# Last expert stage of a two-layer network: GpSimd makes the norm shifts, the down products go by expert, the last layer norm of batch two runs in halves

### What does this kernel compute?

```python
def _L1_ffn_ref(h, router_w, rn_g, rn_b, w1, ln_g, ln_b, w2, on_g, on_b):
    ...
    h_norm = layer_norm(h, rn_g, rn_b)
    g = jax.nn.softmax(jnp.einsum('bsd,ed->bse', h_norm, router_w), axis=-1)
    top2_w, top2_idx = jax.lax.top_k(g, 2)
    top2_w = top2_w / (jnp.sum(top2_w, axis=-1, keepdims=True) + EPS_GATE)
    hid = jnp.einsum('bsd,edh->bseh', h, w1)
    hid = jax.nn.relu(layer_norm(hid, ln_g, ln_b))
    expert_out = jnp.einsum('bseh,ehd->bsed', hid, w2)
    idx = jnp.broadcast_to(top2_idx[..., None], top2_idx.shape + (D,))
    top2_out = jnp.take_along_axis(expert_out, idx, axis=-2)
    out = jnp.sum(top2_out * top2_w[..., None], axis=-2)
    return layer_norm(out, on_g, on_b)
...
    x = x + _L1_ffn_ref(_layernorm(x, axis=-1), L1_ffn_router_w, ...)
```

### Which lines change?

GpSimd makes the shift itself: VectorE leaves the negated mean, and GpSimd multiplies it by the root behind the root. The fourth chunk's hidden values go to banks 4 and 5, the later chunks' banks change with it, the transpose of the second batch's input goes to bank 0, and the router's products and the filler products beside them to bank 1. Hidden products, norms, router and softmax are put in another order. Batch one's down products go by expert as well, the first three of them ahead of batch two's turns or among them, and each expert's output has a bank. The last layer norm runs in three parts: batch one, then the two halves of batch two; each part is stored by itself.

```diff
-        HB = (0, 2, 6)
+        HB = (0, 2, 6, 4, 2, 6, 0, 2)
+        LAST_PARTS = ((0, CB), (CB, CB + 2), (CB + 2, NT))
+        CMB_BANK = ((6, 7, 0, 1), (2, 3, 6, 7))
...
                 pe.wait_ge(s("xnT"), 2 * 5 + c // CB + 1)
-                if c >= 3:
+                if c == 3:
+                    pe.wait_ge(s("x_up"), NT * 5)
+                elif c in (4, 5):
                     pe.wait_ge(s("f_hn"), F_DONE(c - 2))
+                elif c == 6:
+                    pe.wait_ge(s("fsub"), 1)
+                elif c == 7:
+                    pe.wait_ge(s("f_hn"), F_DONE(5))
                 for v in range(2):
-                    i = mm(ps[:, HB[c % 3] + v, :], xnchunk(c), w1_sb[:, v * 512:(v + 1) * 512], start=True, stop=True)
+                    i = mm(ps[:, HB[c] + v, :], xnchunk(c), w1_sb[:, v * 512:(v + 1) * 512], start=True, stop=True)
                 i.then_inc(s("f_h_ps"), 1)
+
+            def f_router(cs):
+
+                for c in cs:
+                    pe.wait_ge(s("xnT"), 2 * 5 + c // CB + 1)
+                    i = mm(ps[:, 1, c * FE:(c + 1) * FE], xnchunk(c), rwgb[:, 0:FE], start=True, stop=True)
+                i.then_inc(s("fl_ps"), 1)
+
+            def keep_warm_beside(n):
+
+                for _ in range(n):
+                    mm(ps[:, 1, P:512], const16[:, 0:P], const16[:, P:512], start=True, stop=True)
 
...
-            def f_down(c):
-
-                pe.wait_ge(s("f_hT"), 8)
...
+            def f_expert(b, e, js, bank):
+
+                for j in js:
                     for v in range(2):
-                        i = mm(ps[:, 6 + c % 2, e * P:(e + 1) * P], hidT[0][:, 2 * e + v, c * P:(c + 1) * P],
+                        i = mm(ps[:, bank, j * P:(j + 1) * P], hidT[b][:, 2 * e + v, j * P:(j + 1) * P],
                                w2_sb[:, (2 * e + v) * P:(2 * e + v + 1) * P], start=(v == 0), stop=(v == 1))
                 i.then_inc(s("f_o_ps"), 1)
 
-            def f_expert(e):
+            def f_expert_first(e):
+
+                pe.wait_ge(s("f_hT"), 2 * e + 2)
+                pe.wait_ge(s("f_hn"), F_DONE(6 if e < 2 else 7))
+                f_expert(0, e, range(CB), CMB_BANK[0][e])
+
+            def f_expert_second(e):
 
                 pe.wait_ge(s("f_hT"), 8 + 2 * e + 2)
-                for j in range(CB):
-                    for v in range(2):
-                        i = mm(ps[:, e, j * P:(j + 1) * P], hidT[1][:, 2 * e + v, j * P:(j + 1) * P],
-                               w2_sb[:, (2 * e + v) * P:(2 * e + v + 1) * P], start=(v == 0), stop=(v == 1))
-                i.then_inc(s("f_oe_ps"), 1)
+                if e == 2:
+                    pe.wait_ge(s("f_cmb"), 1)
+                if e < FE - 1:
+                    f_expert(1, e, range(CB), CMB_BANK[1][e])
+                else:
+                    pe.wait_ge(s("f_cmb"), 2)
+                    f_expert(1, e, range(0, 2), CMB_BANK[1][e])
+                    pe.wait_ge(s("f_cmb"), 3)
+                    f_expert(1, e, range(2, CB), CMB_BANK[0][2])
 
...
             output_half(1, 1)
             f_hidden(1)
             f_hidden(2)
-            keep_warm(2, 5)
             f_hidden(3)
-            turn_batch(5, 1, 5)
-            keep_warm(4, 4)
+            pe.wait_ge(s("f_hn"), F_DONE(1))
             pe.wait_ge(s("rwgb"), 2)
-            pe.wait_ge(s("xnT"), 2 * 5 + 2)
-            for c in range(NT):
-                mm(ps[:, 4, c * FE:(c + 1) * FE], xnchunk(c), rwgb[:, 0:FE], start=True, stop=True)
-            mm(ps[:, 4, NT * FE:(NT + 1) * FE], ones, rwgb[:, FE:2 * FE], start=True, stop=True).then_inc(s("fl_ps"), 1)
-            keep_warm(4, 5)
+            mm(ps[:, 1, NT * FE:(NT + 1) * FE], ones, rwgb[:, FE:2 * FE], start=True, stop=True)
+            f_router(range(CB))
+            keep_warm_beside(3)
+            turn_batch(5, 1, 0)
+            keep_warm_beside(10)
             f_hidden(4)
-            keep_warm(8, 5)
+            f_router(range(CB, NT))
+            f_hidden(5)
             f_turn(0, range(2))
-            f_hidden(5)
+            f_hidden(6)
             f_turn(0, range(2, 4))
-            f_hidden(6)
+            f_hidden(7)
             f_turn(0, range(4, 6))
-            f_hidden(7)
+            f_expert_first(0)
+            f_expert_first(1)
             f_turn(0, range(6, 8))
-            pe.wait_ge(s("f_hn"), F_DONE(6))
-            keep_warm(4, 6)
-            f_down(0)
-            f_down(1)
-            pe.wait_ge(s("f_hn"), F_DONE(7))
-            keep_warm(4, 0)
+            f_expert_first(2)
             f_turn(1, range(2))
-            f_down(2)
+            f_expert_first(3)
             f_turn(1, range(2, 4))
-            f_down(3)
-            f_turn(1, range(4, 5))
-            f_expert(0)
-            f_turn(1, range(5, 6))
-            f_expert(1)
+            f_expert_second(0)
+            f_turn(1, range(4, 6))
+            f_expert_second(1)
             f_turn(1, range(6, 8))
-            f_expert(2)
-            f_expert(3)
+            f_expert_second(2)
+            f_expert_second(3)
...
             f_norm(0)
             f_norm(1)
-            copy_batch(5, 1, 5)
+            copy_batch(5, 1, 0)
             f_norm(2)
             f_norm(3)
             act.wait_ge(s("fsub"), 1)
             A(fsm[:, :, :], fsm[:, :, :], ACT.Exp).then_inc(s("fexp"), 1)
+            f_norm(4)
             for q in range(4):
                 f_relu(0, q)
-            f_norm(4)
+            f_norm(5)
             f_relu(0, 4)
+            f_norm(6)
             f_relu(0, 5)
-            f_norm(5)
+            f_norm(7)
             f_relu(0, 6)
             f_relu(0, 7)
-            f_norm(6)
-            f_norm(7)
             for q in range(8):
                 f_relu(1, q)
 
...
+                V.tensor_scalar(fnm[:, c, :], fmv[:, c, :, 0], -1.0, None, ALU.mult)
                 V.tensor_scalar(fve[:, c, :], fmv[:, c, :, 1], 1e-5, None, ALU.add).then_inc(s("f_ve"), 1)
 
-            def f_shift(c):
-
-                dve.wait_ge(s("f_rs"), c + 1)
-                V.scalar_tensor_tensor(out=fnm[:, c, :], in0=fmv[:, c, :, 0], scalar=-1.0, in1=frs[:, c, :],
-                                       op0=ALU.mult, op1=ALU.mult).then_inc(s("f_st"), 1)
-
...
+            def f_combine(n, b, e, js, bank):
+
+                dve.wait_ge(s("f_o_ps"), n)
+                if e:
+                    dve.wait_ge(s("f_cmb"), FE * b + e)
+                for j in js:
+                    c, src = CB * b + j, ps[:, bank, j * P:(j + 1) * P]
                     if e == 0:
                         i = V.tensor_scalar(otm[:, c, :], src, fw[:, c, 0:1], None, ALU.mult)
                     else:
                         i = V.scalar_tensor_tensor(out=otm[:, c, :], in0=src, scalar=fw[:, c, e:e + 1], in1=otm[:, c, :],
                                                    op0=ALU.mult, op1=ALU.add)
...
+                i.then_inc(s("f_cmb"), 1)
+
+            def last_stats(n):
+
+                c0, c1 = LAST_PARTS[n]
+                dve.wait_ge(s("f_cmb"), (FE, 2 * FE, 2 * FE + 1)[n])
+                for c in range(c0, c1):
+                    i = V.bn_stats(st[:, c, :], otm[:, c, :])
+                link(i)
+                for c in range(c0, c1):
+                    i = V.bn_aggr(mv[:, c, :], st[:, c, :])
+                link(i)
+                V.tensor_scalar(veps[:, c0:c1], mv[:, c0:c1, 1], 1e-5, None, ALU.add).then_inc(s("veps"), 1)
+
+            def last_norm(n):
+
+                c0, c1 = LAST_PARTS[n]
+                dve.wait_ge(s("rstd"), 2 * 6 + n + 1)
+                for c in range(c0, c1):
+                    i = V.tensor_scalar(otm[:, c, :], otm[:, c, :], mv[:, c, 0:1], rstd[:, c:c + 1], ALU.subtract, ALU.mult)
+                link(i)
+                part = otm[:, c0:c1, :]
+                link(V.tensor_tensor(part, part, row("on_g").unsqueeze(1).broadcast_to([P, c1 - c0, D]), ALU.mult))
+                dve.wait_ge(s("xb"), 6 + c0 // CB + 1)
+                V.tensor_tensor(part, part, x_tm[:, c0:c1, :], ALU.add).then_inc(s("final"), 1)
+
+            f_stats(0)
+            add_output(1)
+            ln_stats(5, 1)
+            f_stats(1)
+            ln_norm(5, 1)
+            link(V.tensor_tensor(f2[:, :], rstd[:, :], rstd[:, :], ALU.mult))
+            link(V.tensor_tensor(f2[:, :], f2[:, :], mv[:, :, 1], ALU.mult))
+            V.tensor_scalar(f2[:, :], f2[:, :], 1e-5, None, ALU.add).then_inc(s("f_v2"), 1)
+            f_stats(2)
+            f_stats(3)
+            f_stats(4)
+            dve.wait_ge(s("fl_ps"), 2)
+            dve.wait_ge(s("f_r2"), 1)
...
+            V.tensor_tensor(fsm[:, :, :], lg[:, :, :], f1[:, :].unsqueeze(2).broadcast_to([P, NT, FE]),
+                            ALU.subtract).then_inc(s("fsub"), 1)
+            f_stats(5)
+            dve.wait_ge(s("fexp"), 1)
...
+            f_stats(6)
+            f_stats(7)
+            rank_of(fsm[:, :, :], FE, fw[:, :, :], before4, rank_parts[0], rank_parts[1])
...
```

(127 more changed lines are left out.)

### What does the profiler show before the change?

One profiled execution on the slowest core, in us unless ns is written; L12 is line 12 of the kernel. 1 busy time (PEld: TensorE's weight loads), 2 busy tenths in 40 slices (PEclk: granted clock), 3 DMA queues, 4 the chain that ended last, 5 costly groups with the idle time before them and its releaser, 6 DMA issues.

```text
span 378.3 us, 5666 instructions
## 1 busy us (share of the span) xinstructions
PE 339.2 (90%) x2132; PEld 200.1 (53%) x2132; DVE 264.8 (70%) x687; ACT 147.2 (39%) x291; POOL 63.5 (17%) x72
## 2 busy tenths in 40 slices
PE   8878868969999999999999989999999999798990
PEld 2644656636663443454458655556535334365880
DVE  5489966897748445867975565887784258867585
ACT  1587650304521645244410234113315440559530
POOL 5206435000015200110000110000130001522311
PEclk9999998999999999999999999999999999899996
DMA  7710000000001000000000030000000000000000
GB/s 217 260 58 3 0 0 2 0 0 2 0 2 29 2 0 3 0 2 0 1 0 2 2 112 2 0 3 2 2 0 0 2 2 1 0 1 3 2 28 28
DMA packets 5214, 7.25 MB, mean 19 GB/s; under 512 B 1347, under 2 KB 4035, under 8 KB 5059
## 3 DMA queue, kind: packets, MB, share of 16 engines
q1 hardware_dynamic: 5187, 6.89, 5.6%
HBM read 6.36 MB, written 0.52 MB: 18 GB/s over the span
## 4 chain that ended last, share of the span: by engine, by line
PE 56%; DVE 18%; issue 4%; ACT 2%; POOL 1%; POOLq 0%; DVEq 0%; ACTq 0%
PE ps L621 4%; PE ps L774 4%; PE ps L776 4%; PE ps L799 4%; PE ps L602 3%; PE ps L867 3%; PE ps L327 3%; PE ps L634 3%; PE ps L638 2%; PE ps L891 2%; DVE fst L1829 2%; PE ps L538 2%; PE ps L988 2%; DVE st L1404 2%; DVE mxp L1558 2%
## 5 line engine op out<-in xcount | busy, mean ns | idle before, releaser
L327 PE MATMUL ps<-half 128*128 128x512 bf16 x188 | 50.8, 401 | 1.3 <-POOL xnT L1981 1.1
L1471 DVE TENSOR_REDUCE Mx<-ps 128x4 f32<-128x1024 f32 x32 | 37.3, 1217 | 10.5 <-PE ps L454 10.5
L1947 POOL TENSOR_TENSOR rstd<-veps,half 128x4 f32<-128x4 f32 x12 | 12.3, 1026 | 191.9 <-DVE veps L1409 173.7
L1558 DVE TENSOR_REDUCE mxp<-ps 128x8 f32<-128x616 f32 x32 | 24.7, 796 | 13.5 <-PE ps L602 13.5
L327 PEld LDWEIGHTS ps<-half 128*128 128x128 bf16 x188 | 19.2, 107 | 25.3 <-issue 11.2
L1080 ACT ACTIVATE xnT<-ps 128x512 f32<-128x512 f32 x12 | 7.2, 597 | 52.7 <-PE ps L333 52.7
L454 PE MATMUL ps<-bd,Qp 128*128 128x512 f32 x64 | 22.2, 440 | 3.0 <-DVE Mx L1471 2.0
L602 PE MATMUL ps<-Kbd,Qh_f 32*128 32x308 f32 x128 | 22.1, 456 | 0.8 <-DVE mxp L1558 0.6
L621 PE MATMUL ps<-Qh_f,Kbd 32*103 32x512 f32 x96 | 22.3, 624 | 0.3
L1776 DVE TENSOR_TENSOR big<-ps,Wtab 128x512 f32<-128x512 f32 x32 | 19.8, 681 | 1.2 <-PE ps L867 1.2
L1264 ACT ACTIVATE aux<-ps 103x512 f32<-103x512 f32 x32 | 16.8, 598 | 9.1 <-PE ps L622 9.1
(11 more groups left out here) (337 smaller groups left out, 723.0 us busy)
## 6 DMA issues: line engine op xcount, KB each, us to landing
wm_sb<-wm_dram SPq DMA_DIRECT2D x1, 1728.0 KB, 7.4
wm_sb<-w_dram SPq DMA_DIRECT2D x2, 512.0 KB, 4.1
cst<-consts_dram SPq DMA_DIRECT2D x1, 576.0 KB, 6.7
x_tm<-x_dram SPq DMA_DIRECT2D x2, 256.0 KB, 3.2
rowsb<-rows_dram SPq DMA_DIRECT2D x1, 512.0 KB, 7.6
wb_sb<-wb_dram SPq DMA_DIRECT2D x1, 512.0 KB
out_dram<-bd_f SPq DMA_DIRECT2D x2, 256.0 KB, 2.2
wr_sb<-wr_dram SPq DMA_DIRECT2D x1, 320.0 KB, 6.9
```

Of the source, the lines that this page charges most:

```text
L327: mm(ps[:, bank, 0:cols], const16[:, 0:P], const16[:, 0:cols], start=True, stop=True)
L1471: V.tensor_reduce(Mx[:, j, b, 4 * g:4 * g + 4], ps[:, pair:pair + 2, :].rearrange("p v (h n) -> p (v h) n", n=NS), AXX, ALU.max).then_inc( ...
L1558: V.tensor_reduce(mxp[:, b, j, 64 * u:64 * u + 64:HD].rearrange("p (v h) -> p v h", v=2), ps[:, bank:bank + 2, 0:4 * NC].rearrange("p v (h ...
```

### How fast was the old version?

| what | value |
|---|---|
| time, median of 3 runs (lowest to highest) | 380.27 us (379.22 to 381.11) |
| the profiled execution: time, span | 380.06 us, 378.3 us |
| PE busy, share of the span | 339.2 us, 90% |
| DVE busy | 264.8 us, 70% |
| ACT busy | 147.2 us, 39% |
| POOL busy | 63.5 us, 17% |
| mean granted clock of TensorE, share of full speed | 0.982 |

### Did it help?

Faster: a run takes 2.5% less time than it did.

The changed kernel takes 370.91 us (median of 4 runs, 370.16 to 372.5), the kernel before 380.69 us in the same comparison: a ratio of 0.9754, with a 95% interval of 0.9708 to 0.98. That is 9.8 us less. The profiled execution took 371.43 us, with a span of 369.6 us.

A forecast was written before the change was run, and what follows sets the result against it. It took a chain across VectorE, GpSimd and ScalarE for each chunk's norm as the bound. Turns 3.3 us earlier, a 1.87 us group and a tail cut from 7.6 to about 5 gave 7.5, less 0.7: 373.5 us, range 371.2 to 377.0.

The forecast's parts named there:

- The first step: In the last stage's norm chain, the change takes the wait for GpSimd's root out of VectorE; no size of its own.
- The step that ScalarE becomes the limit: From about 334.5 us ScalarE has some 16 us of work; batch two's turns start near 350.3, 3.3 us earlier.
- One product group leaves the stretch behind the turns: Three of batch one's four product groups precede batch two's turns instead of two, taking 1.87 us from behind them.
- The tail, from 7.6 to about 5 us: Behind TensorE's end: three of four last combines go beside TensorE, the first half's 1.01 us root hides under the second half.
- The 0.7 us taken off for GpSimd: Deduction from the gain for GpSimd's unmeasured small multiply and its bias adds, which now fall among VectorE's statistics.
- The way to end slower: Multiply lengthens each norm's wait about 1 us, ScalarE starts late, fewer fillers let TensorE's clock halve: 383 us; slower 0.03.
- the 383 us that the forecast named: Time if late norms and a halved clock make 14.4 us of TensorE work grow past the gain; slower 0.03.

### Why was the prediction right in its direction and short in its size?

The forecast was 373.5 us, from 371.2 to 377.0; the measured 370.91 us lies just under that range. The forecast had 6.8 us of gain, the runs 9.8. The traced stage, from its first hidden product to the end of the span, took 60.74 us before and 51.30 after, 9.44 less.

**The main cause.** In the kernel before, two lines of work ran beside each other, and the change shortens both. One is VectorE's line of statistics, waits for GpSimd's root, and shifts: the chain that ended last follows it from 335.40 us to the end of the last shift at 351.58. The other is the exchange between TensorE and ScalarE, in which ScalarE, between the fourth norm and the eighth, stood idle 1.75 and 1.15 us for TensorE's turns, and 1.88 us for the last shift, 4.78 us in all. In the changed kernel ScalarE runs from the fourth norm to the eighth without a wait, busy 10.86 of the 11 us from 335 to 346 us. It frees TensorE with the sixth norm, and TensorE then runs without a gap from 343.07 us to its end at 361.97. From the fourth norm's start to batch two's turns it was 19.84 us and is now 15.08. That is 4.76 of the 4.97 us by which the turns start earlier. Neither part does it alone. With the shift moved and the old order the traced stage was 2.06 us shorter, with the new order and the shift left on VectorE 7.11 us, with both 9.44 us: there the new order of TensorE's products, ScalarE's norms and the work behind them is the larger part. The medians agree on the whole but less on the parts: 380.79 us with the shift moved alone (ratio 1.0017, 0.9986 to 1.0047), 375.03 us with the new order alone (ratio 0.9869), 370.91 us with both (ratio 0.9754).

**The first step, that the wait for the root leaves VectorE's line.** It was named first, as if it carried the gain. With the new order it is worth 2.33 us in the traced stages, 3.0 us between the fastest runs and 4.1 us between medians; in the old order 2.06 us in the one traced stage and nothing in the median.

**The step that ScalarE becomes the limit, and turns start 3.3 us earlier.** Right up to the sixth norm, and mis-sized: 4.97 us. The forecast gave ScalarE some 16 us from the fourth norm at 334.5 us to the turns. In the trace the norm starts at 334.30 in a stage that began 0.74 us later, so 0.94 us earlier, and from there to the turns it is 15.08 us. ScalarE's operations there add up to 16.27 us, but each starts 0.11 to 0.20 us before the one ahead of it ends, which the forecast didn't count. Behind the sixth norm TensorE sets the time: the last norm ends at 347.92 us, and the turns begin at 349.38 behind a product group.

**One product group leaves the stretch behind the turns, 1.87 us.** Right: that stretch went from 14.43 to 12.59 us, 1.84 less, counted in the two traces.

**The tail, from 7.6 to about 5 us.** It went from 7.62 to 5.49 us. The forecast gave part of this to halving the last layer norm; with that norm whole the tail took 5.86 us, and the time was 371.06 us. So 0.37 us of the 2.13 are the halves, by the traces. The rest goes with batch two's combine: it begins at 354.90 us now, beside TensorE's products, and began at 365.84 before, behind batch one's layer norm and its root. This is read from the two traces and was not isolated. The store's end, 0.50 us closer, wasn't in the sum.

**The 0.7 us taken off for GpSimd never came.** The multiply takes 0.20 us, and the bias adds of 1.28 us leave the statistics beside them at 1.43 us. The forecast's sum was also 0.3 us short of its own terms: 3.3, 1.87 and 2.6 us make 7.8, not 7.5. With the turns (1.7 us more than forecast), these two and the store account for the miss, less 0.5 us that the tail gave short.

**The way to end slower, a late multiply and a fall of the granted clock, did not come.** The changed kernel was granted 1.00 from 317 to 353.6 us. A fall did cost time in another kernel: with the changed kernel's products but ScalarE's old order TensorE stopped three times for 3.02 us, the mean clock behind the second stop fell to 0.64 in a stretch of 9 us, and the kernel took 383.06 us. That this is the 383 us that the forecast named is chance: 9.06 us of the loss are the stops that ScalarE's order made, and 2.89 us the slower products.

**What is left open.** The fourth chunk's banks and the halves are shown to be small (370.76 us with that chunk held back, 371.06 us with the last norm whole), and the twelve filler products around the fifth chunk's hidden products don't make the gain (379.27 us with them out and the shift moved, in the old order). The other fillers were not taken out alone, and the shift on VectorE was priced at one placing only, with the router's ranking ahead of the last statistics. Within the order, the early fifth chunk, the norms ahead of evictions, the products among the turns and batch two's early combine were not told apart: ScalarE's order taken back by itself cost 12 us through TensorE's line, so it doesn't size the norms' part.

### What carries over to other kernels?

In a stage where engines hand work to each other, look for every line of work that is nearly as long as the one that ended last. Here moving the shift alone shortened one such line, and that made the traced stage 2.06 us shorter and left the median where it was; with the other line shortened too the stage was 9.44 us shorter. Then find the engine whose work would fill the stretch without waits (here ScalarE, 15 us of norms and evictions) and order the others so that it always has the next operation ready. That engine's idle time, 4.78 us, was close to what the turns gained, 4.97 us. An order of two engines must be moved together: with TensorE's new order and ScalarE's old one the kernel was 12 us slower than with both.

### What did the runs show of the hardware?

A shift of 128x4 with two inputs in SBUF takes 0.16 us on VectorE. Started 0.06 us behind a GpSimd add over 128x512 it took 1.22 us, once in the kernel before and once in the changed kernel with the shift left on VectorE; in the latter another, started 0.38 us behind an add, took 0.91 us. In that kernel both ended within 0.03 us of the add beside them. In the changed kernel statistics that read PSUM kept their 1.43 us beside such adds. The Trainium skill, "SBUF — State Buffer", section "Who interferes with whom", says that a VectorE instruction with two SBUF inputs contends with a GpSimd instruction that reads SBUF, and one with at most one SBUF input outside the two-port modes does not; the traces agree, with shifts of 0.91 to 1.22 us in the first case and statistics of an unchanged 1.43 us in the second.

GpSimd's root takes 1.01 us on 128x4 and 0.70 us on 128x2, its multiply on 128x4 only 0.20 us: most of the root's time is the power itself.

The granted clock of TensorE fell in the kernel before behind an idle stretch of 2.10 us (0.81 from 326 to 335 us, with a chunk's hidden products at 2.49 us instead of 1.95), and stayed at 1.00 behind stretches of 1.66 us (the fourth chunk held back) and 1.31 us (the shift alone moved). The length of the stop alone doesn't tell: with ScalarE's old order three stops of 3.02 us stand in one execution, and behind the first (343.4 to 346.2 us) and the third (359.8 to 362.0 us) the clock was 1.00, behind the second (349.2 to 356.0 us) 0.55.
